# A constant turned while TensorE would be idle, new orders for the first seven steps, and a 257-column split of v

## The edit

- TensorE transposes the identity 62 times into a PSUM bank, in four pieces with a wait between them, ahead of tile 0's transposes.
- The orders of loads, GpSimd, TensorE, ScalarE and VectorE over the first seven steps are rewritten. Each part of x has its own semaphore for its high half, so that the parts can be taken in another order.
- The raw row term c is carried as column 257 of v's split (the pitch of a half goes from 256 to 258 elements) and `c_row` is formed by VectorE in two calls (`c_rows`); ScalarE's one-column operation per tile is gone.

`x_hi_part` and `x_lo_part` signal and wait on `x_hi_done[g]`; these lines and the new semaphores are left out below.

```diff
@@ -106,7 +107,8 @@
         x1_t = [sb(f"x1_t{i}", [P, D]) for i in range(2)]
         xt_hi = sb("xt_hi", [P, KD, N], F16)
         xt_lo = sb("xt_lo", [P, KD, N], F16)
-        v_split = sb("v_split", [P, NT, 2 * D], F16)
+        v_split = sb("v_split", [P, NT, 2 * VW], F16)
+        c_sum = sb("c_sum", [P, NT])
         c_row = sb("c_row", [P, NT])
         y_t = sb("y_t", [P, KD, N])
         yt_hi = [sb(f"yt_hi{i}", [P, KD, P], F16) for i in range(2)]
...
@@ -315,9 +319,9 @@
             for name, src in ((wq_s, wq), (wk_s, wk)):
                 sp.dma_start(name[:, :, :], src.rearrange("(k p) d -> p k d", p=P)).then_inc(w_loaded, 16)
             sp.dma_start(bk_s[:, :], bk).then_inc(w_loaded, 16)
+            load_x(3)
             load_adj1(2)
             load_x(2)
-            load_x(3)
             load_adj1(3)
             load_adj1(4)
             sp.dma_start(wv_s[:, :, :], wv_t.rearrange("(k p) d -> p k d", p=P)).then_inc(wv_loaded, 16)
...
@@ -402,20 +406,20 @@
                 nc.gpsimd.tensor_scalar(bq_wide[:, k, :], ones[:, :], bq_s[:, k:k + 1], None,
                                         ALU.mult).then_inc(bq_wide_done, 1)
             x_lo_part(1)
+            x_lo_part(3)
             head_norm(2)
-            x_lo_part(3)
             head_norm(3)
+            row_rstd(0)
+            head_norm(4)
             pool.wait_ge(wv_loaded, 16 * 2)
             nc.gpsimd.tensor_scalar(wv_u[:, :, 0:D], wv_s[:, :, :], W_SCALE, None, ALU.mult).then_inc(wv_u_done, 1)
-            row_rstd(0)
-            head_norm(4)
+            keep_x1(0)
             head_norm(5)
-            row_rstd(1)
             pool.wait_ge(wv_hi_done, 1)
             nc.gpsimd.tensor_tensor(wv_lo[:, :, :], wv_u[:, :, :], wv_hi[:, :, :],
                                     ALU.subtract).then_inc(wv_lo_done, 1)
-            keep_x1(0)
             head_norm(6)
+            row_rstd(1)
             for s in range(5, NT + 4):
                 if s - 3 < NT:
                     layer1_step(s)
...
@@ -452,10 +456,10 @@
                                             start=(k == 0), stop=(k == KD - 1))
                 last.then_inc(g_done, 1)
-            def product_group(p, t, g, right):
+            def product_group(p, t, g, right, lo):
                 for j in range(g * LANES, (g + 1) * LANES):
-                    for a, (left, c) in enumerate(((t_hi[t], 0), (t_hi[t], D), (t_lo[t], 0))):
+                    for a, (left, c) in enumerate(((t_hi[t], 0), (t_hi[t], lo), (t_lo[t], 0))):
                         last = nc.tensor.matmul(ps_o[p][:, 0:D], left[:, j, :], right[:, j, c:c + D],
                                                 start=(j == 0 and a == 0), stop=(j == NT - 1 and a == 2))
                 if g == NG - 1:
...
@@ -537,9 +541,21 @@
                     pe.wait_ge(first_lo_done, m * NG + g + 1)
                 elif g == LAST:
                     pe.wait_ge(last_lo_done, rows(m))
-                product_group(m % 2, m % TURNS, g, x_split)
+                product_group(m % 2, m % TURNS, g, x_split, D)
+
+            def keep_busy(count):
+
+                for i in range(count):
+                    nc.tensor.transpose(ps_o[1][:, 0:P], ident[:, :], ident[:, :])
             pe.wait_ge(ident_ready, 1)
+            keep_busy(20)
+            pe.wait_ge(adj_half_loaded[0], 16)
+            keep_busy(16)
+            pe.wait_ge(count_done, 1)
+            keep_busy(12)
+            pe.wait_ge(head_done, 1)
+            keep_busy(14)
             first_transposes(0)
             weight_product()
             weight_biases()
...
@@ -550,14 +566,29 @@
             for g in range(NG):
                 inc_product(1, g)
             last_transposes(3)
-            for s in range(4, NT + 2):
+            for g in range(NG):
+                inc_product(2, g)
+            last_transposes(4)
+            for g in range(NG):
+                inc_product(3, g)
+            x1_transpose(0)
+            x1_transpose(1)
+            last_transposes(5)
+            v_y_product(0)
+            last_transposes(6)
+            inc_product(4, 0)
+            inc_product(4, 1)
+            v_y_product(1)
+            x1_transpose(2)
+            inc_product(4, 2)
+            inc_product(4, 3)
+            for s in range(7, NT + 2):
                 inc_product(s - 2, 0)
                 if s < NT:
                     last_transposes(s)
                 inc_product(s - 2, 1)
                 x1_transpose(s - 4)
-                if s >= 5:
-                    v_y_product(s - 5)
+                v_y_product(s - 5)
                 inc_product(s - 2, 2)
                 inc_product(s - 2, 3)
...
@@ -672,10 +703,8 @@
                 v, y = v_bank(t), y_bank(t)
                 act.wait_ge(v_done, t + 1)
-                nc.scalar.activation(v_split[:, t, 0:D], v[:, 0:D], ACT.Copy, scale=1.0 / (X_SCALE * W_SCALE))
-                nc.scalar.activation(c_row[:, t:t + 1], v[:, D:D + 1], ACT.Identity,
-                                     scale=2 * QK_SCALE / (X_SCALE * W_SCALE),
-                                     bias=c_bias[:, :]).then_inc(v_hi_done, 1)
+                nc.scalar.activation(v_split[:, t, 0:D + 1], v[:, 0:D + 1], ACT.Copy,
+                                     scale=1.0 / (X_SCALE * W_SCALE)).then_inc(v_hi_done, 1)
                 act.wait_ge(y_done, t + 1)
                 for m in range(KD):
                     nc.scalar.activation(y_t[:, m, t * P:(t + 1) * P], y[:, m * P:(m + 1) * P], ACT.Identity,
...
@@ -702,29 +731,29 @@
             second_mask_half()
             x_hi_part(0)
+            first_hi_tile(0)
             x_hi_part(1)
-            first_hi_tile(0)
-            x_hi_part(2)
             x_hi_part(3)
             first_hi_tile(1)
+            x_hi_part(2)
             mask_tile(3)
             mask_tile(4)
             first_hi_tile(2)
-            inc_hi_tile(3)
-            mask_tile(5)
-            act.wait_ge(wv_u_done, 1)
-            act.wait_ge(w_bias_done, 2 + KD)
-            nc.scalar.copy(wv_hi[:, :, :], wv_u[:, :, :]).then_inc(wv_hi_done, 1)
             act.wait_ge(g_done, 1)
             for m in range(KD):
                 nc.scalar.activation(g_hi[:, m, :], ps_w[:, m * D:(m + 1) * D], ACT.Copy,
                                      scale=W_SCALE).then_inc(g_hi_done, 1)
+            inc_hi_tile(3)
+            mask_tile(5)
             last_hi_group(3)
+            act.wait_ge(wv_u_done, 1)
+            act.wait_ge(w_bias_done, 2 + KD)
+            nc.scalar.copy(wv_hi[:, :, :], wv_u[:, :, :]).then_inc(wv_hi_done, 1)
             inc_hi_tile(4)
             mask_tile(6)
             last_hi_group(4)
+            mask_tile(7)
             xt_hi_tile(0)
-            mask_tile(7)
             inc_hi_tile(5)
             for s in range(5, NT + 2):
                 layer1_step(s)
...
@@ -868,13 +897,13 @@
             def v_lo_tile(t):
                 dve.wait_ge(v_hi_done, t + 1)
-                nc.vector.scalar_tensor_tensor(out=v_split[:, t, D:2 * D], in0=v_bank(t)[:, 0:D],
-                                               scalar=1.0 / (X_SCALE * W_SCALE), in1=v_split[:, t, 0:D],
+                nc.vector.scalar_tensor_tensor(out=v_split[:, t, VW:VW + D + 1], in0=v_bank(t)[:, 0:D + 1],
+                                               scalar=1.0 / (X_SCALE * W_SCALE), in1=v_split[:, t, 0:D + 1],
                                                op0=ALU.mult, op1=ALU.subtract).then_inc(v_lo_done, 1)
             def x_lo_part(g):
                 ts = slice(g * XT, (g + 1) * XT)
-                dve.wait_ge(x_hi_done, g + 1)
+                dve.wait_ge(x_hi_done[g], 1)
                 nc.vector.tensor_tensor(x_split[:, ts, D:2 * D], xs[:, ts, :], x_split[:, ts, 0:D],
                                         ALU.subtract).then_inc(x_lo_done[g], 1)
...
@@ -935,29 +964,29 @@
             inc_tile(1)
             degree(1)
             first_lo_tile(0)
+            x_lo_part(0)
             dve.wait_ge(adj_loaded[2], 16)
             nc.vector.tensor_scalar(mask[0][:, :], adj_s[:, 2, :], 0.0, 0.0, ALU.is_gt, ALU.add,
                                     accum_out=count[:, 0:1]).then_inc(count_done, 1)
-            x_lo_part(0)
+            x_lo_part(2)
             inc_tile(2)
             degree(2)
-            x_lo_part(2)
             first_lo_tile(1)
+            edge(0)
             inc_tile(3)
             degree(3)
-            edge(0)
+            x1_tile(0)
             first_lo_tile(2)
             weight_bias_tiles()
             inc_lo_tile(3)
             inc_tile(4)
             degree(4)
-            weight_lo_tiles()
-            x1_tile(0)
             edge(1)
             inc_tile(5)
             degree(5)
             inc_lo_tile(4)
             last_lo_group(3)
+            weight_lo_tiles()
             last_lo_group(4)
             for s in range(5, NT + 2):
                 layer1_step(s)
...
@@ -972,6 +1001,16 @@
                 cs = slice(c * BANK, (c + 1) * BANK)
```

(27 more changed lines are left out.)

## The computation

```python
def layernorm(x, eps=1e-5):
    return (x - mean(x)) / sqrt(var(x) + eps)            # over the last axis

# x: (2048, 256) f32; adj: (2048, 2048) f32, mostly zero, diagonal positive
def layer0(cur, adj):
    head = (adj > 0)
    head = head / max(sqrt(sum(head * head, -1)), 1e-12)
    inc = adj + head
    return (inc @ cur) / sum(inc, -1)

def layer1(x, adj, Wq, bq, Wk, bk, Wv, bv):
    q, k, v = x @ Wq.T + bq, x @ Wk.T + bk, x @ Wv.T + bv
    a = q @ k.T / sqrt(256) + adj + adj
    return softmax(a) @ v

x = layernorm(x + layer0(x, adj))
x = layernorm(x + layer1(x, adj, ...))
```

## Baseline

| | before |
|---|---|
| time, median of 3 | 328.31 us |
| profiled execution | 325.21 us, span 323.4 us |
| PE busy | 297.3 us (92%) |
| DVE busy | 240.9 us (74%) |
| ACT busy | 180.0 us (56%) |
| POOL busy | 93.0 us (29%) |
| mean granted clock of TensorE | 0.989 |

### One profiled run, no edit

The page is one execution under the profiler, slowest core; times in us unless marked ns, Lnnn a source line. Parts: engine busy times, 40 slices in busy tenths (PEclk is TensorE's granted clock), DMA queues, the critical chain, the costliest instruction groups (busy, mean ns, idle before and its releaser), DMA issues.

```text
span 323.4 us, 6520 instructions
## 1 busy us (share of the span) xinstructions
PE 297.3 (92%) x2368; PEld 230.3 (71%) x2368; DVE 240.9 (74%) x522; ACT 180.0 (56%) x235; POOL 93.0 (29%) x94
## 2 busy tenths in 40 slices
PE   0597876999999999999999999999999999999993
PEld 0597764899999999986456676667766676667783
DVE  3899998989999998345557787865696667865662
ACT  1769989899999953133655333455324542354320
POOL 1472376667777774211000000110011101100010
PEclk9979998999999999999999999999999999999999
DMA  7996499999999958700499999999888898895790
GB/s 251 369 397 266 86 196 244 226 275 222 243 242 239 231 97 139 273 0 2 155 236 204 223 240 230 246 263 229 169 226 227 220 203 208 211 235 106 146 148 33
DMA packets 117974, 65.97 MB, mean 204 GB/s; under 512 B 108608, under 2 KB 113600, under 8 KB 114112
## 3 DMA queue, kind: packets, MB, share of 16 engines
q1 hardware_dynamic: 117952, 65.68, 84.7%
HBM read 36.57 MB, written 2.10 MB: 120 GB/s over the span
## 4 chain that ended last, share of the span: by engine, by line
issue 53%; PE 28%; POOL 3%; DVE 3%; POOLq 0%; ACT 0%; DVEq 0%
PE ps_o L459 20%; PE ps_s L522 3%; PE ps_t L515 2%; POOL rstd L374 1%; PE ps_s L468 1%; PE ps_s L515 1%; PE ps_t L495 1%; POOL wv_lo L415 1%; DVE adj_s L796 1%; POOLq L425 0%; DVE z L834 0%; DVE x_t L845 0%; DVE stats L837 0%; POOL xs L380 0%; DVE yt_lo L1009 0%
## 5 line engine op out<-in xcount | busy, mean ns | idle before, releaser
L374 POOL TENSOR_TENSOR rstd<-var_eps,minus_half 128x1 f32<-128x1 f32 x32 | 40.3, 1260 | 190.7 <-DVE var_eps L841 190.7
L459 PE MATMUL ps_o<-x_split,t_hi 128*128 128x256 f16 x512 | 86.4, 275 | 1.7 <-DVE x_split L878 1.7
L459 PE MATMUL ps_o<-v_split,t_hi 128*128 128x256 f16 x512 | 84.7, 273 | 0.5 <-DMA t_lo<-row_lo 0.5
L742 ACT ACTIVATE adj_s<-adj_s,exp_bias 128x2048 f32<-128x2048 f32 x15 | 30.1, 2004 | 80.2 <-DVE exp_bias L985 80.1
L459 PE MATMUL ps_o<-x_split,t_lo 128*128 128x256 f16 x256 | 70.1, 274 | 0.0
L459 PE MATMUL ps_o<-v_split,t_lo 128*128 128x256 f16 x256 | 69.8, 273 | 0.0
L459 PEld LDWEIGHTS ps_o<-v_split,t_hi 128*128 128x128 f16 x512 | 50.0, 98 | 9.7 <-issue 1.2
L459 PEld LDWEIGHTS ps_o<-x_split,t_hi 128*128 128x128 f16 x512 | 49.9, 99 | 7.6 <-DVE x_split L878 1.9
L573 PE MATMUL ps_s<-xt_hi,yt_hi 128*128 128x512 f16 x128 | 48.5, 379 | 1.4 <-DVE chunk_max L973 1.4
L573 PE MATMUL ps_s<-xt_lo,yt_hi 128*128 128x512 f16 x128 | 48.5, 379 | 0.0
L573 PE MATMUL ps_s<-xt_hi,yt_lo 128*128 128x512 f16 x128 | 48.5, 379 | 0.0
(11 more groups left out here) (116 smaller groups left out, 423.6 us busy)
## 6 DMA issues: line engine op xcount, KB each, us to landing
adj_s<-in_adj SPq DMA_DIRECT2D x30, 1024.0 KB, 6.0
adj_s<-in_adj SPq DMA_DIRECT2D x4, 512.0 KB, 5.5
xs<-in_x SPq DMA_DIRECT2D x4, 512.0 KB, 8.8
out<-out_t SPq DMA_DIRECT2D x16, 128.0 KB, 2.6
t_hi<-row_hi SPq DMA_TRANSPOSE x30, 4.3
t_lo<-row_lo SPq DMA_TRANSPOSE x30, 4.3
wq_s<-in_wq SPq DMA_DIRECT2D x1, 256.0 KB, 7.8
wk_s<-in_wk SPq DMA_DIRECT2D x1, 256.0 KB, 7.7
```

The source lines that it names most:

```text
L374: nc.gpsimd.tensor_tensor(rstd[:, :], var_eps[:, :], minus_half[:, :], ALU.pow).then_inc(rstd_done, 1)
L459: last = nc.tensor.matmul(ps_o[p][:, 0:D], left[:, j, :], right[:, j, c:c + D], start=(j == 0 and a == 0), stop=(j == NT - 1 and a == 2))
L742: nc.scalar.activation(prob[b], score, ACT.Exp, scale=2.0, bias=exp_bias[:, :], accum_out=den[:, :]).then_inc(exp_done, 1)
```

## On the chip

The kernel now needs 0.61% less time.

| | after |
|---|---|
| time, median of 15 runs | 323.42 us (322.85 to 325.34) |
| the kernel before, median of 15 runs | 325.12 us |
| ratio to before | 0.9939, 95% interval 0.9918 to 0.9960 |
| profiled execution | 323.02 us, span 321.2 us |
| PE busy | 304.6 us, of which 8.96 us are the turned constant |

The change makes the kernel 0.6% faster, about 2.0 us (325.12 x 0.0061; by the interval 1.3 to 2.7 us). The 328.31 us at the top was a median of three; over 15 runs the kernel before takes 325.12 us, and the gain is counted from there.

A forecast was written before the change was run, and what follows sets the result against it. The prediction took TensorE to bound the kernel from 53 us on, with VectorE and ScalarE nearly as full. 3.5 us from VectorE's lead plus about 2 from packing made 5.5 us, giving 322.5 us, range 318.0 to 326.5.

The forecast's parts named there:

- within 2%: Whole kernel: the time lands within 2% of the kernel before, chance 0.64; faster by over 2% had 0.3, slower 0.06.
- Step 1: TensorE, tile 0's transposes: the early fast clock saves 1.7 us, most of it hidden because VectorE sets when product 0 runs.
- Step 2: VectorE up to tile 6: about 1.9 us, some 0.8 and a 1.40 us wait return; some 3.5 us ahead.
- Step 3: TensorE, products 2 and 3 before x1's first transpose: better packing gives about 2 us; a wait of about 3 us remains.
- Step 4: TensorE's first 60 us: what is taken out counts only as far as VectorE and ScalarE, nearly as full, can follow.
- I expect nothing: Layer 2: the 257th column removes a short ScalarE operation per tile, with no gain expected there.
- The rival: Start of TensorE: 62 constant transposes at 0.23 us each, 14.1 us, delay tile 0 by 4 us; 331 us, no separate chance.

## Looking back

### Why the prediction was right in the time and wrong in the gain

**The time.** 322.5 us was forecast with a range of 318.0 to 326.5, and 323.42 us was measured; "within 2%" was the likeliest case and came out. But it was counted from a median of three runs, 328.31 us, and over 15 runs the kernel before takes 325.12 us. The gain that was forecast was 5.5 us; the one measured is 2.0 us (ratio 0.9939). The base was 3.2 us too high and the gain 3.5 us too large, and the two nearly cancel: that the time came so close is luck.

**What makes the gain.** The turned constant and the new orders of the streams, and only together. With the new orders and no turned constant the kernel took 324.95 us (0.9986 of before, 0.9961 to 1.0012); with the turned constant in the old orders 326.27 us (1.0013, 0.9983 to 1.0044); with both 323.42 us. The new orders of the loads, of GpSimd and of ScalarE were not run apart from VectorE's. The link is ScalarE's high half of x part 2. The new order puts it behind the copies of tile 1's transposes, and VectorE's split of that part before tile 2's sum. So TensorE's speed in its first 20 us sets VectorE's stream: with the slow clock VectorE waited 2.4 us there and began tile 2's sum at 26.13 us, with the fast one 0.90 us and 23.73 us. In the old order that sum starts at 21.7 to 22.0 us either way, and the time that a fast TensorE gains there it spends idle (3.51 us in the profiled execution, the longest of its twelve, with the slow clock after it: 0.61 us for two matmuls instead of 0.38).

**Step 1, most of the 1.7 us that the fast clock saves on tile 0 is hidden, as VectorE is busy and sets when product 0 can run: wrong.** The reasoning was read from the old order, in which VectorE waits for nothing of TensorE's. In the new one it does, and the turning is worth 324.95 - 323.42 = 1.5 us of the 2.0. The clock did not stay up in every execution: in the profile of the changed kernel it was 0.50 from 19.0 to 22.4 us, and with the row term c as before it was 1.00 there; the wait for part 2 of x was 0.90 and 0.6 us. The Trainium skill, "TensorE: Matmul & The Clock Gate", Part 1, says that TensorE's throttled state is the default and that activity releases it; the trace agrees: sixteen transposes of tile 0 take 3.65 us after an idle start and 1.97 us after 8.96 us of turning the constant.

**Step 2, VectorE 3.5 us ahead at tile 6: the size was wrong, it is 2.24 us.** The terms that were named (1.9, 0.8 and 1.40 us) add up to 4.1, so 0.6 us had been taken off without a reason. The sum of tile 2 did fall from 4.21 to 2.34 us once GpSimd's split of x no longer ran beside it, and the 1.40 us wait ahead of tile 6's sum did go. The Trainium skill, "SBUF — State Buffer", section "SBUF: two separate sides", tells of a shared port pair that VectorE (when both its inputs lie in SBUF) and GpSimd take exclusively for a whole instruction, the other being blocked. The trace fits that: before, GpSimd's split ran from 21.66 us for 2.13 us and the sum started at 21.73, and what was left of the split plus a sum alone (2.06 + 2.34 = 4.40 us) is near the 4.21 measured. The trace also shows that the clash was moved and not ended: VectorE's split of x part 0 now takes 1.76 us instead of 1.22, and GpSimd's two splits 5.20 us instead of 2.13 each. With 0.5 us more there and 0.90 us of waiting for x part 2, the 1.9 + 0.8 us that were summed became about 0.8 (2.24 less the 1.40 of the other wait).

**Step 3, about 2 us from TensorE's packing, with the wait of about 3 us for x1 of tile 1 and a slow clock after it as before: wrong as a term of its own.** TensorE's lead over the kernel before was 3.63 us at step 7, 1.4 us more than VectorE's 2.24. That surplus is mostly the clock. The wait came (2.66 us), but in this profiled execution the slow clock after it did not; before, the slow stretch made the 56 matmuls and transposes from x1's turn to the next turn of adjacency columns take 7.34 us; at the fast clock the same pieces take 5.70 us (65.45 to 71.15 us in the changed kernel). With the row term c as before, which has the same early orders, the clock was 0.50 from 50.6 to 54.0 us, and there TensorE led by 2.98 us and VectorE by 2.70 (its sum of tile 6 at 47.02 us): 0.3 us of surplus, not 2. Nor can the order be added as a part: TensorE's new order in the old kernel took 326.86 us, and the old order in the changed kernel 326.46 us, both slower than before. In the first ScalarE waited 3.64 us for x1's later turn, in the second TensorE waited 5.25 us for the weight split that VectorE now makes later.

**Step 4, the gain counts as far as VectorE and ScalarE can follow: right, and left out of the sum.** VectorE needs 7.14 us for a step without waits, TensorE 7.23, so all but the shortest waits in VectorE's stream show in the step: the first three steps from step 7 on, in which VectorE waited 0.20 to 0.26 us for ScalarE, took 7.42 to 7.49 us. From step 7 to the end of layer 1 the lead fell from 3.63 to 2.77 us. With one more VectorE operation per step (7.36 us without waits) the kernel took 324.34 us. Busy time, 6.77 of 7.00 us, suggests 0.23 us of room; about 0.1 us is there.

**Layer 2, "I expect nothing": wrong by 0.6 us.** The lead fell from 2.77 to 1.78 us ahead of the first product with v, which starts 5.0 us after TensorE's last wait in the scores instead of 4.0; about 0.4 us came back at the end. This comes with the turned constant (last section). For the 257th column itself the forecast held: with the row term c as before the kernel took 0.9938 of its before.

**The rival, all 62 turns at the slow clock and tile 0 about 4 us late (331 us): did not happen.** The 62 turns took 8.96 us in all and tile 0 started at 11.62 us, against 11.49 before.

The expected 5.5 us thus went to 3.63 us at step 7, 2.77 us at the end of layer 1, 1.78 us at the first product with v, and 2.2 us in the span.

### What to carry to other kernels

When streams that meet at semaphores are reordered, read each term of the gain in the new order: what was hidden before (a slow clock) can become what everything hangs on, and an order of one engine may cost time without the order of the others that it was made for. Take an engine's room from the time between two like operations in a stretch without waits, not from its busy share: a VectorE step of 7.14 us without any wait was counted busy for 6.92. Take the baseline from more than three runs before a gain of 1 or 2% is judged.

### What was not expected of the hardware

Every kernel with the 62 turned constants began its first product with v 5.0 to 5.2 us after its last wait in the scores, and every kernel without them 4.0 us after it. TensorE's timeline without the turning but with all else of the change:

```profile
162.51 0.39 PE L597 MATMUL ps_s<-xt_hi,yt_hi 128*128 128x512 f16 x1 [1.40 <-DVE chunk_max L995]
...
166.49 0.38 PE L463 MATMUL ps_o<-v_split,t_hi 128*128 128x256 f16 x2
```

and with the turning alone in the kernel before:

```profile
165.55 0.39 PE L585 MATMUL ps_s<-xt_hi,yt_hi 128*128 128x512 f16 x1 [1.40 <-DVE chunk_max L985]
...
170.70 0.38 PE L459 MATMUL ps_o<-v_split,t_hi 128*128 128x256 f16 x2 [1.08 <-DMA t_lo<-row_lo]
```

The profile puts the wait down to a DMA transpose (`t_lo`) that is issued at the same distance in both, 0.64 us before the scores wait ends. It lands 4.5 us after its issue in the three kernels without the turning and 5.5 to 5.6 us after it in the five with it. The traces also show what falls into it. A DMA queue that the profile calls "instruction" moves a block of 16 KB every now and then. In the five kernels with the turning such a block comes 1.7 to 1.9 us after the end of the scores wait, while the transpose is under way; in the three without it, 10.2 to 10.3 us after it. There the block meets the next `t_lo` transpose, which then takes 5.5 to 5.6 us, and a block near 310 us goes with TensorE's wait of 0.5 to 0.6 us at 313 us, which no kernel with the turning has. Over the eight traces, from 155 to 300 us, the 18 `t_lo` transposes that such a block met more than 0.5 us after their issue took 4.9 to 5.6 us, and of the other 95 all but four at most 4.5 us.

So 62 instructions at the start of TensorE's stream move the instruction blocks, and with them the transposes that land late: 1.0 us lost near 164 us, about 0.5 us regained near 313. That the blocks are what delays the transposes is read from this coincidence and not from a run of its own; another number of turns was not tried.
